# A two-phase transformer kernel on one core: output stored in three pieces at the end, the second pair's x loaded later, a wait moved to its first use

## The chip, the cores and the metric

One core of a Trainium2 chip runs the whole program. TensorE (PE) multiplies, VectorE (DVE) and ScalarE (ACT) move and split results, GpSimd (POOL) sorts indices and issues some loads, SyncE (SP) issues most DMAs. The metric is the device time of one launch in microseconds; lower is better.

## The reference

128 sequences ("batches") of 64 tokens by 1024 channels. Each has an id out of 16, which picks its mixing matrix and its 1024x1024 weight.

```python
def _L0_cond_ref(x, weights, condition):
    W = weights[condition]
    return jnp.einsum('bct,bcd->bdt', x, W)
# _L0_attn_ref: qkv = x @ Wqkv + bqkv; softmax(q k^T * scale) @ v; @ Wo + bo   (one head, d = 256, 64 tokens)
# _L0_cond2_ref: w = weight[adapter_ids]; jnp.einsum('bsi,boi->bso', x, w)
# _L0_ffn_ref: hidden @ W.T + b + top-1 of four LoRA ranks (8, 16, 32, 64), by a softmax gate
x = x + _L0_attn_ref(_L0_cond_ref(x, L0_cond_weights, itok_B_0_15), L0_attn_Wqkv, ...)
x = x + _L0_ffn_ref(_L0_cond2_ref(x, itok_B_0_15, L0_cond2_weight), L0_ffn_W, ...)
```

## The kernel before, in words

All products are made in fp16 with the operands split into a high and a low half ("hi" made by ACT, "lo" by DVE), three matmuls for one. The program has two phases, and each engine has its own list of instructions, written out by hand and tied to the others by semaphores.

**Phase A** (0 to about 810 us) is the attention. It works on pairs of batches; a step `a_step(i, q)` handles one pair, four steps make one turn `i`, and four batches make a group, whose output product is added to x in the ring `xr`. While TensorE works on a pair it has the next pair's projection (`z_part`, L1168 of the profile) as filler between the dependent products. In a step it issues, in this order: filler part 0 and 1; the products of z with the mixing matrix (into `qkps`, L1125 to L1127); filler 2 and 3; output products of the group before (`out_products`); the scores (it waits for `qkl` of DVE, L949); and so on. In steps (0, 0) and (0, 1) there is no group before, so there are no output products: ACT and DVE use those places to split chunks 8 to 11, the output weights `wo` (`chunk_hi`, `chunk_lo`, L646 and L894).

**The start.** SP issues, one after the other on one queue: the ids, pair 0's x, projection weight chunks 0 and 1, the biases, chunks 2 to 4, pair 1's x (512 KB, L385), then, after a wait for the ids, chunk 5, the first mixing matrices (`load_mix`), chunks 6 and 7, and after these the first unit of the second weights and more. ACT splits chunks 0 to 7 in order, with `mix_hi(0, 0)` behind chunk 5 and `x_hi(0, 1)` behind chunk 6; DVE does the same with the low halves. TensorE multiplies pair 0 with chunk after chunk (`z_part(0, 0, range(K), start_up=True)`), waiting for each chunk's low half. Meanwhile POOL sorts the ids (`find_segments`, L527 to L536); its result goes through TensorE in `sort_keys` (L1142), behind pair 0's projection.

**A wait between two steps.** Between `a_step(0, 1)` and `a_step(0, 2)` TensorE waits for all of chunks 0 to 11 (`s_wl` at `K + 4`) and for the sorted rows to be copied out of PSUM (`s_sort`). The first product that reads the output weights is in `out_products(0, 0, [0])` in `a_step(0, 2)`, behind filler 2 and 3.

**Phase B** (to the end) is the second layer. Batches are read in sorted order, each chunk `m` of 128 output channels is made by `ffn` (L1299, L1301, L1308, L1309) and added into the ring by DVE (`residual`, L920 and L924), which counts `s_res` up by one per chunk. Eight chunks of four batches make an output group. **The end:** when the last group's eight chunks are done, `store_out(IB - 1, 1)` issues four DMAs (L449), one for each batch, 256 KB each; SP then waits for all stores.

Of the kernel before, what the change touches and what calls it, by code (L numbers as in the profile page):

```python
# [26 lines left out]
S = 64  # L27
T = 1024
K = T // P
# [6 lines left out]
BT = K * S  # L36
PT2 = 2 * BT
GR = 2 * PT2
# [4 lines left out]
TS = 4  # L43
PIECES = ((0, T), (T, T + T // 2), (T + T // 2, 2 * T))
NPC = len(PIECES)

SX = 16.0
SZ = 4.0
# [14 lines left out]
def wait(eng, sem, i, a, b):  # L63

    if isinstance(i, int):
        if a * i + b > 0:
            eng.wait_ge(sem, a * i + b)
    else:
        assert a + b > 0, "the first looped step would wait for nothing: peel it"
        eng.wait_ge(sem, a * i + b)  # L70


def build(nc, NB, x_in, ids_in, wc_in, wqkv_in, wo_in, w2_in, w_in, ag_in, bl_in, bias_in, gb_in, out, x1, ws):
# [3 lines left out]
    NSL, GB, IB = NP, GA, IA  # L77
# [4 lines left out]
    FA = 8 * GA  # L82

    ctx = ExitStack()
    with ctx:
# [3 lines left out]
        def sem(name):  # L89
            return ctx.enter_context(nc.semaphore(name))  # L90
# [110 lines left out]
        S_OWN, S_SLOT, S_COUNT, S_UPTO, S_KEYS, S_ROWKEYS, S_SEGMENTS = 3, 10, 11, 12, 23, 24, 40  # L201
# [14 lines left out]
        s_wh, s_wl = sem("weight_hi_made"), sem("weight_lo_made")  # L216
        s_cst, s_pm0, s_zero = sem("constants_made"), sem("pool_memsets"), sem("zeros_made")
        s_bq = sem("scaled_biases")
        s_sort, s_sp = sem("sort_step"), sem("sort_products")
        s_order = sem("order_ready")  # L220
        s_x, s_slots = [sem("x_even_loaded"), sem("x_odd_loaded")], sem("first_slots_loaded")
        s_st = [sem("x1_even_stored"), sem("x1_odd_stored")]
        s_last = sem("x1_last_stored")
        s_out = [sem("out_even_stored"), sem("out_odd_stored")]
# [11 lines left out]
        s_f, s_ft, s_res = sem("out_chunk_done"), sem("residual_biased"), sem("out_chunk_residual")  # L236
# [32 lines left out]
        def group_cols(g, lo=0, n=GR):  # L269

            return xr[:, bass.ds((g % RING) * GR + lo, n)]
# [44 lines left out]
        def _(sp):  # L316
# [5 lines left out]
            def load_mix(i, q):  # L322

                n = q % 4

                wait(sp, s_wcl, i, 4, q - 3)
                sp.sem_inc(s_turn_sp, 1)
                for b in range(2):
                    e = sp.value_load(idr_i[0:1, bass.ds(8 * i + 2 * q + b, 1)], min_val=0, max_val=NC - 1)
                    dst = wcf[b * S:(b + 1) * S, n, :].rearrange("p (t d) -> p t d", t=2)[:, :, b * S:(b + 1) * S]  # L330
                    src = wc_in[bass.ds(e, 1), :, :, :].rearrange("a c t d -> (a c) t d")
                    sp.dma_start(dst, src).then_inc(s_wc[n], 16)

            def load_chunk(n):
                src, dst, _, _ = chunks[n]
                sp.dma_start(dst, src).then_inc(s_chunk[n], 16)
# [8 lines left out]
            def load_unit(i, q):  # L345

                if isinstance(i, int) and 4 * i + q >= UNITS_A:
                    n = 4 * i + q - UNITS_A
                    src = w_in[:, n * UNIT:(n + 1) * UNIT]
                else:  # L350
                    src = w2_in[bass.ds(i, 1), :, q * UNIT:(q + 1) * UNIT].rearrange("a p n -> (a p) n")
                sp.dma_start(stage[:, q % 2, :], src).then_inc(s_unit[q % 2], 16)
# [6 lines left out]
            def unit_turn(i, q, load=True):  # L359

                wait(sp, s_wul, i, 4 * NPC, NPC * (q - 1))
                sp.sem_inc(s_turn_sp, 1)
# [7 lines left out]
            def batches(i, u):  # L370

                return [sp.value_load(order[0:1, bass.ds(SRC + 4 * (2 * i + u) + b, 1)], min_val=0, max_val=NB - 1)
                        for b in range(4)]
# [8 lines left out]
            sp.dma_start(bias[:, :], bias_in).then_inc(s_bias, 16)  # L382
            for n in range(2, 5):
                load_chunk(n)
            sp.dma_start(group_cols(0, PT2, PT2), x_in[0, :, PT2:GR]).then_inc(s_x[0], 16)  # L385
            sp.wait_ge(s_ids, 32)
            sp.wait_ge(s_zero, 1)
            load_chunk(5)
            load_mix(0, 0)
            for n in range(6, K):  # L390
                load_chunk(n)
            load_mix(0, 1)
            for n in range(2):
                sp.sem_inc(s_us[n], 16)
# [49 lines left out]
            def store_out(i, u):  # L444
                rs = batches(i, u)
                wait(sp, s_res, i, 16, FA + 8 * (u + 1))
                sp.sem_inc(s_turn_sp, 1)
                for b, r in enumerate(rs):
                    sp.dma_start(out[bass.ds(r, 1), :, :].rearrange("a p n -> (a p) n"),  # L449
                                 group_cols(2 * i + u, b * BT, BT)).then_inc(s_out[u], 16)  # L450
# [8 lines left out]
            def body_b(i, first=False, last=False):  # L459
                for u in range(2):  # L460
                    if not last:
                        rs = batches(i + 1, u)
                        wait(sp, s_out[u], i, 64, 0)
                        sp.sem_inc(s_turn_sp, 1)
                        wait(sp, s_x[u], i, 64, 16 * IA + 64 * u)
                        sp.sem_inc(s_turn_sp, 1)
                        load_slots(i + 1, u, rs)
                    if first and u == 1:
                        for q in range(2, 4):
                            sp.wait_ge(s_wul, NPC * (UNITS_A + q - 1))  # L470
                            load_unit(IA, q)
                    if u == 1:
                        store_out(i, 0)
                    elif not first:
                        store_out(i - 1, 1)
# [2 lines left out]
            with sp.Fori(1, IB - 1) as i:  # L478
                body_b(i)
            body_b(IB - 1, last=True)  # L480
            store_out(IB - 1, 1)
            for u in range(2):
                sp.wait_ge(s_out[u], 64 * IB)


        @block.gpsimd
# [141 lines left out]
        def _(act):  # L628
            Copy, Iden = ACT.Copy, ACT.Identity

            def x_hi(i, q, phase_b=False):

                x_ready(act, i, q, phase_b)
                for b in range(2):
                    last = nc.scalar.activation(split_view(q, b, 0), batch_view(i, q, b), Copy, scale=SX)  # L635
                last.then_inc(s_xh, 1)

            def mix_hi(i, q):
                wait(act, s_wc[q % 4], i, 32, 32 * (q // 4 + 1))
                wait(act, s_u, i, 4, q - 1)  # L640
                nc.scalar.activation(wch[:, q % 2, :], wcf[:, q % 4, :], Copy, scale=SC).then_inc(s_wch, 1)
# [7 lines left out]
            x_hi(0, 0)  # L649
            for n in range(K):  # L650
                chunk_hi(n)
                if n == 5:
                    mix_hi(0, 0)
                if n == 6:
                    x_hi(0, 1)

            def unit_hi(i, q, pieces, final=None):

# [123 lines left out]
            def b_step(i, q, first=False, last=False):  # L782
# [15 lines left out]
                if first and q < 2:  # L798
                    unit_hi(IA, 2 * q, range(NPC), 2 * q)
                if not (last and q == 3):  # L800
                    x_hi(i, q + 1, phase_b=True)
                y_set(i, q, 2)
                if first and q < 2:
                    unit_hi(IA, 2 * q + 1, range(NPC), 2 * q + 1)
                y_set(i, q, 3)
# [21 lines left out]
        def _(dve):  # L827
# [40 lines left out]
            def unit_lo(i, q, pieces, final=None):  # L868

                for c in pieces:  # L870
                    wait(dve, s_wuh, i, 4 * NPC, NPC * q + c + 1)
                    lo, hi = PIECES[c]
# [4 lines left out]
            def x_lo(i, q, b, phase_b=False):  # L877

                x_ready(dve, i, q, phase_b)
                wait(dve, s_xh, i, 4, (NP if phase_b else 0) + q + 1)  # L880
                e = v.scalar_tensor_tensor(out=split_view(q, b, 1), in0=batch_view(i, q, b), scalar=SX,  # L881
                                           in1=split_view(q, b, 0), op0=ALU.mult, op1=ALU.subtract)
                if b == 1:
                    e.then_inc(s_xl, 1)

            def mix_lo(i, q):
                wait(dve, s_wch, i, 4, q + 1)
                v.scalar_tensor_tensor(out=wcl[:, q % 2, :], in0=wcf[:, q % 4, :], scalar=SC, in1=wch[:, q % 2, :],
                                       op0=ALU.mult, op1=ALU.subtract).then_inc(s_wcl, 1)
# [10 lines left out]
            for n in range(K):  # L900
                chunk_lo(n)
                if n == 0:
                    link(dve_copy(2, UPTO, trps[0:NC, 0:1]))
                if n == 5:
                    mix_lo(0, 0)
                if n == 6:
                    for b in range(2):
                        x_lo(0, 1, b)

            def residual(i, u, ms, phase_b=False):  # L910

# [163 lines left out]
            def b_step(i, q, first=False, last=False):  # L1075
# [11 lines left out]
                if first and q < 2:  # L1087
                    unit_lo(IA, 2 * q, range(NPC), 2 * q)
                if j == 0 and before:
# [28 lines left out]
        def _(pe):  # L1118
# [55 lines left out]
            def out_products(i, u, ms):  # L1174

                wait(pe, s_ol, i, 4, 2 * u + 2)
                for m in ms:
                    wait(pe, s_res, i, 16, 8 * u + m - 1)
                    c = slice(m * P, (m + 1) * P)
                    three(wops[m % 2][:, 0:2 * P],  # L1180
                          [(wo_h[:, d, c], wo_l[:, d, c], oh[:, u, d, :], ol[:, u, d, :]) for d in range(2)]
                          ).then_inc(s_f, 1)
# [59 lines left out]
            a_step(0, 0)  # L1242
            sort_rows()
            a_step(0, 1)
            pe.wait_ge(s_wl, K + 4)
            pe.wait_ge(s_sort, S_SEGMENTS + 1)
            a_step(0, 2)
            a_step(0, 3)
            with pe.Fori(1, IA - 1) as i:
# [144 lines left out]
```

## Time and profile before

| | us |
|---|---|
| median of 3 runs (2295.94 to 2296.12) | 2296.03 |
| profiled execution, its own time | 2296.87 |
| its span (first to last instruction) | 2295.2 |
| TensorE busy | 2251.0 (98%) |
| VectorE / ScalarE busy | 1238.0 / 953.9 |

Times in the profile are counted from the start of the span. Matmuls are pipelined: a row's end lies past the start of the next one. An idle time in brackets is that of the engine before the row, with what ended it. The time between the span and the execution's own time, 1.67 us, lies around the span.

### The profile page before, as it was taken

To read this page: it belongs to the slowest core of one execution; us is meant where nothing else is said; L and a number is where in the kernel's file an instruction comes from. 1 tells how busy PE (TensorE), PEld (TensorE's weight loads), DVE (VectorE), ACT (ScalarE), POOL (GpSimd) and SP (SyncE) were. 2 spreads that over 40 slices of the span, in tenths; PEclk is the share of its full clock that TensorE was granted. 3 is DMA by queue.
4 is the path that set the end of the run, shared out by engine and by line. 5 is a ranking of instruction groups with operands and counts; after the bars stand their busy time and mean duration, and the time that the engine had idled before them with its cause. 6 is when DMAs were issued, how large, how long until landed. Compare 5 with 4: busy or idle time off the path is not lost.

```text
span 2295.2 us, 73807 instructions
## 1 busy us (share of the span) xinstructions
PE 2251.0 (98%) x28506; PEld 1753.5 (76%) x28506; DVE 1238.0 (54%) x3438; ACT 953.9 (42%) x2461; POOL 61.6 (3%) x128
## 2 busy tenths in 40 slices
PE   7999999999999879999999999999999999999998
PEld 4777777777777578887878787878787878787876
DVE  7777777777777753444344434443444344434443
ACT  5776777667776642222222222222222222222221
POOL 4000000000000000000000000000000000000000
PEclk9999999999999999999999999999999999999999
DMA  7668777677677742131123132113215132331303
GB/s 286 250 256 303 266 275 286 259 279 278 247 278 261 282 162 112 39 130 57 53 97 130 57 128 95 57 57 129 94 57 201 41 111 72 115 112 39 130 20 111
DMA packets 108960, 356.46 MB, mean 155 GB/s; under 512 B 27600, under 2 KB 28752, under 8 KB 79184
## 3 DMA queue, kind: packets, MB, share of 16 engines
q1 hardware_dynamic: 97584, 279.84, 33.7%
q0 software_dynamic: 10112, 72.36, 8.5%
q8 instruction: 184, 3.01, 0.5%
q10 hardware_dynamic: 1056, 1.05, 0.1%
q14 instruction: 24, 0.20, 0.0%
HBM read 218.99 MB, written 134.22 MB: 154 GB/s over the span
## 4 chain that ended last, share of the span: by engine, by line
PE 95%; DMA 2%; DVE 1%; issue 1%; SPq 0%; ACT 0%; POOL 0%; DVEq 0%; ACTq 0%; POOLq 0%
PE bank L1168 21%; PE bank L1299 19%; PE bank L1270 19%; PE bank L1272 10%; PE bank L1301 10%; PE bank L1125 4%; PE bank L1126 4%; PE bank L1127 4%; PE bank L1281 1%; PE bank L1308 1%; PE bank L1309 1%; DMA stage<-w_in 1%; PE bank L1283 1%; DMA x<-xr 1%; DVE wf L874 0%
## 5 line engine op out<-in xcount | busy, mean ns | idle before, releaser
L1270 PE MATMUL bank<-xs,w 128*128 128x128 f16 x8192 | 627.9, 220 | 9.4 <-DVE xs L881 9.4
L1168 PE MATMUL bank<-w,xs 128*128 128x384 f16 x3072 | 552.9, 327 | 4.4 <-DVE w L894 4.4
L1270 PEld LDWEIGHTS bank<-xs,w 128*128 128x128 f16 x8192 | 480.9, 98 | 11.3 <-issue 9.9
L1299 PE MATMUL bank<-y,wf 128*128 128x512 f16 x2048 | 483.8, 379 | 0.8 <-DVE xr L924 0.8
L763 ACT ACTIVATE zh<-bank 128x256 f32<-128x256 f32 x256 | 97.7, 382 | 779.7 <-PE bank L1272 776.9
L1168 PEld LDWEIGHTS bank<-w,xs 128*128 128x128 f16 x3072 | 290.5, 98 | 164.8 <-DVE w L894 2.6
L1272 PE MATMUL bank<-xs,w 128*128 128x64 f16 x8192 | 407.3, 193 | 0.0
L920 DVE SCALAR_TENSOR_TENSOR xr<-bank,xr 128x256 f32 (+1 forms) x256 | 108.8, 425 | 432.5 <-PE bank L1309 387.5
L1299 PEld LDWEIGHTS bank<-y,wf 128*128 128x128 f16 x2048 | 197.0, 98 | 186.5 <-DVE xr L924 1.1
L1272 PEld LDWEIGHTS bank<-xs,w 128*128 128x128 f16 x8192 | 337.3, 98 | 0.0
L1301 PE MATMUL bank<-y,wf 128*128 128x256 f16 x2048 | 265.3, 273 | 0.0
L1301 PEld LDWEIGHTS bank<-y,wf 128*128 128x128 f16 x2048 | 200.4, 98 | 77.8
L1013 DVE SCALAR_TENSOR_TENSOR zl<-bank,zh 128x256 f32<-128x256 f32 x256 | 108.0, 422 | 250.0 <-ACT zh L763 250.0
L924 DVE SCALAR_TENSOR_TENSOR xr<-bank,xr 128x256 f32 (+1 forms) x512 | 216.2, 423 | 48.7 <-PE bank L1127 39.1
L678 ACT ACTIVATE xr<-xr,bias (+1 forms) x512 | 237.8, 503 | 2.8 <-DVE xr L924 2.8
L765 ACT CAST y<-zl 128x256 f16<-128x256 f32 x256 | 103.6, 405 | 220.9 <-DVE zl L1013 220.9
L881 DVE SCALAR_TENSOR_TENSOR xs<-xr,xs 128x512 f16<-128x512 f16 (+1 forms) x256 | 170.5, 687 | 33.2 <-ACT xs L635 25.6
L874 DVE SCALAR_TENSOR_TENSOR wf<-stage,wf 128x512 f16<-128x512 f32 (+1 forms) x204 | 170.4, 865 | 7.6 <-ACT wf L665 7.6
L1017 DVE TENSOR_TENSOR y<-zl,y 128x256 f16<-128x256 f32 x256 | 108.8, 425 | 120.6 <-ACT y L765 120.6
L665 ACT ACTIVATE wf<-stage 128x512 f16<-128x512 f32 (+1 forms) x204 | 151.2, 784 | 5.4 <-DMA stage<-w_in 5.4
L635 ACT ACTIVATE xs<-xr 128x512 f16 (+1 forms) x256 | 145.8, 616 | 7.2 <-DMA xr<-x_in 5.4
L1125 PE MATMUL bank<-oh,w 128*128 128x256 f16 x512 | 140.2, 274 | 2.8 <-DVE ol L986 2.6
(158 smaller groups left out, 2087.1 us busy)
## 6 DMA issues: line engine op xcount, KB each, us to landing
stage<-w_in SPq DMA_DIRECT2D x68, 1024.0 KB, 8.9
w<-ws POOLq DMA_DIRECT2D x68, 1024.0 KB, 6.6
ws<-wf SPq DMA_DIRECT2D x64, 1024.0 KB, 6.9
out<-xr SPq DMA_DIRECT2D x128, 256.0 KB, 2.3
xr<-x_in SPq DMA_DIRECT2D x31, 1024.0 KB, 8.0
x<-xr SPq DMA_DIRECT2D x31, 1024.0 KB, 4.4
xr<-x SPq DMA_DIRECT2D x124, 256.0 KB, 3.5
wcf<-wc_in SPq DMA_DIRECT2D x128, 32.0 KB, 4.5
```

What stands on the lines that cost most here:

```text
L635: last = nc.scalar.activation(split_view(q, b, 0), batch_view(i, q, b), Copy, scale=SX)
L665: nc.scalar.activation(unit_halves(q, final)[0][:, lo:hi], stage[:, q % 2, lo:hi], Copy, scale=SW).then_inc(s_wuh, 1)
L678: nc.scalar.activation(ring, ring, Iden, bias=bias[:, b0 + m:b0 + m + 1]).then_inc(s_ft, 1)
L874: v.scalar_tensor_tensor(out=low[:, lo:hi], in0=stage[:, q % 2, lo:hi], scalar=SW, in1=high[:, lo:hi], op0=ALU.mult, op1=ALU.subtract).the ...
L881: e = v.scalar_tensor_tensor(out=split_view(q, b, 1), in0=batch_view(i, q, b), scalar=SX, in1=split_view(q, b, 0), op0=ALU.mult, op1=ALU.s ...
L924: v.scalar_tensor_tensor(out=ring, in0=src[m % 2][:, 0:2 * P].rearrange("p (b s) -> p b s", b=4), scalar=scale, in1=ring, op0=ALU.mult, op ...
L1125: mm(dst, ah, bh, start=(k == 0), stop=False)
L1168: e = mm(zps[q % 2][h][:, 0:384], lhs, rhs[:, k, h * 384:(h + 1) * 384], start=(k == 0 and lhs is a and rhs is wq_h), stop=(k == K - 1 and ...
L1270: mm(both, hi[:, k, c], x_k, start=(k == 0), stop=False)
L1272: e = mm(y_m[:, at], lo[:, k, c], x_pair[:, k, at], start=False, stop=(k == K - 1))
L1299: mm(fps[m % 2][:, :], wf_h[:, k, c], yhl[:, u, k, :], start=(k == 0), stop=False)
L1301: mm(fps[m % 2][:, 0:2 * P], wf_l[:, k, c], yh[:, u, k, :], start=False, stop=False)
```

## The change

Three edits in code that is unrolled, outside the loops. One: the last group's output is stored in three pieces, chunks 0 to 3, 4 and 5, 6 and 7, each as soon as its chunks are done, four DMAs for a piece; a DMA of the last piece moves 128 partitions of 512 bytes, 64 KB. Two: pair 1's x is issued behind projection chunk 7, and ACT and DVE split it, and the first mixing matrices, behind chunk 7. Three: TensorE's two waits between the steps stand in `out_products`, ahead of the first output product.

```diff
+TAIL = ((0, 4), (4, 6), (6, 8))
@@ SP, start
             for n in range(2, 5):
                 load_chunk(n)
-            sp.dma_start(group_cols(0, PT2, PT2), x_in[0, :, PT2:GR]).then_inc(s_x[0], 16)
             sp.wait_ge(s_ids, 32)
             sp.wait_ge(s_zero, 1)
             load_chunk(5)
             load_mix(0, 0)
             for n in range(6, K):
                 load_chunk(n)
+            sp.dma_start(group_cols(0, PT2, PT2), x_in[0, :, PT2:GR]).then_inc(s_x[0], 16)
             load_mix(0, 1)
@@ SP, end
-            store_out(IB - 1, 1)
-            for u in range(2):
-                sp.wait_ge(s_out[u], 64 * IB)
+            rs = batches(IB - 1, 1)
+            for lo, hi in TAIL:
+                sp.wait_ge(s_res, FA + 16 * IB - K + hi)
+                for b, r in enumerate(rs):
+                    sp.dma_start(out[bass.ds(r, 1), :, lo * S:hi * S].rearrange("a p n -> (a p) n"),
+                                 group_cols(GB - 1, b * BT + lo * S, (hi - lo) * S)).then_inc(s_out[1], 16)
+            sp.wait_ge(s_out[0], 64 * IB)
+            sp.wait_ge(s_out[1], 64 * (IB - 1 + len(TAIL)))
@@ ACT, start (DVE the same with mix_lo and x_lo)
             for n in range(K):
                 chunk_hi(n)
-                if n == 5:
-                    mix_hi(0, 0)
-                if n == 6:
-                    x_hi(0, 1)
+            mix_hi(0, 0)
+            x_hi(0, 1)
@@ TensorE
             def out_products(i, u, ms):
                 wait(pe, s_ol, i, 4, 2 * u + 2)
+                if isinstance(i, int) and i == 0 and u == 0 and 0 in ms:
+                    pe.wait_ge(s_wl, K + 4)
+                    pe.wait_ge(s_sort, S_SEGMENTS + 1)
@@
             a_step(0, 1)
-            pe.wait_ge(s_wl, K + 4)
-            pe.wait_ge(s_sort, S_SEGMENTS + 1)
             a_step(0, 2)
```

Of TensorE, the start of `a_step(0, 2)`, before. `weight_lo_made` is `s_wl` and `sort_step` is `s_sort`:

```order
L1168 MATMUL bank<-w,xs 128x384 [waits x_lo,z_lo,sort_step,weight_lo_made]
L1168 MATMUL bank<-w,xs 128x384 x11
L1125 MATMUL bank<-wch,zh 128x128 [waits mix_lo,z_lo]
```

The same place and the first output product, 15 rows further on, after the change:

```order
L1170 MATMUL bank<-w,xs 128x384 [waits z_lo,x_lo]
L1170 MATMUL bank<-w,xs 128x384 x11
L1127 MATMUL bank<-wch,zh 128x128 [waits mix_lo,z_lo]
...
L1170 MATMUL bank<-w,xs 128x384 x12
L1127 MATMUL bank<-oh,w 128x256 [waits sort_step,weight_lo_made,o_lo]
```

The wait moved behind 24 matmuls of the projection and the 12 of the mixing.

Of ScalarE, the start, from projection chunk 5 on, before (`w<-w` is a chunk's high half, `wch` the mixing matrices, `xs` pair 1's x):

```order
L646 ACTIVATE w<-w 128x768 [waits chunk5_loaded]
L641 ACTIVATE wch<-wcf 128x256 [waits mix0_loaded]
L646 ACTIVATE w<-w 128x768 [waits chunk6_loaded]
L635 ACTIVATE xs<-xr 128x8x64 [waits x_even_loaded]
L635 ACTIVATE xs<-xr 128x8x64
L646 ACTIVATE w<-w 128x768 [waits chunk7_loaded]
```

And after the change:

```order
L652 ACTIVATE w<-w 128x768 [waits chunk5_loaded]
L652 ACTIVATE w<-w 128x768 [waits chunk6_loaded]
L652 ACTIVATE w<-w 128x768 [waits chunk7_loaded]
L647 ACTIVATE wch<-wcf 128x256 [waits mix0_loaded]
L641 ACTIVATE xs<-xr 128x8x64 [waits x_even_loaded]
L641 ACTIVATE xs<-xr 128x8x64
```

The same six instructions; the three chunks come first.

## Rows read from the trace of the kernel before

**Rows 1.** The page: shares of the chain that ended last.
```profile
PE 95%; DMA 2%; DVE 1%; issue 1%; SPq 0%; ACT 0%; POOL 0%; DVEq 0%; ACTq 0%; POOLq 0%
```

**Rows 2.** Waits, first 60 us: engine, line, whom for: us, times, longest.
```profile
PE bank L1168 <- DVE w L894: 4.4, 2, 2.3
```

**Rows 3.** Timeline, weight loads, the start: start, duration us, engine, line, operation, count [idle].
```profile
15.60 0.15 PEld L1168 LDWEIGHTS bank<-w,xs 128*128 128x128 f16 x1 [0.17 <-issue]
15.91 4.38 PEld L1168 LDWEIGHTS bank<-w,xs 128*128 128x128 f16 x27 [0.17 <-issue]
...
20.45 0.81 PEld L1168 LDWEIGHTS bank<-w,xs 128*128 128x128 f16 x6 [0.16 <-DVE w L894]
```

**Rows 4.** Timeline, the start, of ScalarE, VectorE and GpSimd.
```profile
15.08 0.84 ACT L646 ACTIVATE w<-w 128x768 f16<-128x768 f32 x1 [1.63 <-DMA w<-wqkv_in]
...
17.00 1.13 ACT L635 ACTIVATE xs<-xr 128x512 f16<-128x512 f32 x2
...
18.24 1.29 DVE L881 SCALAR_TENSOR_TENSOR xs<-xr,xs 128x512 f16<-128x512 f32 x2
19.45 0.95 DVE L894 SCALAR_TENSOR_TENSOR w<-w 128x768 f16<-128x768 f32 x1
20.55 0.33 POOL L536 TENSOR_SCALAR wf<-ident,per_c 16x16 f32<-16x16 f32 x1
```

**Rows 5.** Timeline of SP's issues, the start.
```profile
10.06 1.07 SPq L336 DMA_DIRECT2D w<-wqkv_in  x2
```

**Rows 6.** DMA issues of 5.9:6.0, then of 10.5:10.9 us: count, KB each, us to landing.
```profile
xr<-x_in SPq DMA_DIRECT2D x1, 512.0 KB, 8.0
...
w<-wqkv_in SPq DMA_DIRECT2D x2, 384.0 KB, 6.4
```

**Rows 7.** Windows: stretch, length, busy of each engine, clock, DMA share, GB/s.
```profile
16.00:17.00 1.00, 1.00 (x8) 0.61 (x7) 1.00 (x2) 0.98 (x2) 0.96 (x1) 1.00 1.06 395
```

**Rows 8.** Timeline, `a_step(0, 1)` into `a_step(0, 2)`: TensorE, ScalarE, VectorE.
```profile
45.18 0.22 PE L1127 MATMUL bank<-uh,zl 128*128 128x128 f16 x1
47.68 2.12 PE L1168 MATMUL bank<-w,xs 128*128 128x384 f16 x12 [2.28 <-DVE w L894]
...
52.92 0.22 PE L1125 MATMUL bank<-qkh 128*128 128x128 f16 x1
46.87 1.59 ACT L665 ACTIVATE wf<-stage 128x1024 f16<-128x1024 f32 x2
50.51 1.14 ACT L701 ACTIVATE qkh<-bank,biasq 128x128 f16<-128x128 f32 x4 [2.05 <-PE bank L1127]
46.94 0.68 DVE L894 SCALAR_TENSOR_TENSOR w<-w 128x512 f16<-128x512 f32 x1
48.06 1.82 DVE L874 SCALAR_TENSOR_TENSOR wf<-stage,wf 128x1024 f16<-128x1024 f32 x2
51.69 1.13 DVE L949 SCALAR_TENSOR_TENSOR qkl<-bank,biasq,qkh 128x128 f16<-128x128 f32 x4 [1.81 <-ACT qkh L701]
```

**Rows 9.** Chain of waits, start of phase B: start, us, what.
```profile
802.50 12.96 DMA x<-xr
```

**Rows 10.** Timeline, the end: chunk 6 added; SP's four issues, then the fourth alone.
```profile
2286.68 0.42 DVE L924 SCALAR_TENSOR_TENSOR xr<-bank,xr 128x256 f32<-128x256 f32 x1
...
2290.20 2.27 SPq L449 DMA_DIRECT2D out<-xr  x4
2292.13 0.34 SPq L449 DMA_DIRECT2D out<-xr  x1
```

**Rows 11.** Landing of the first and the fourth of these.
```profile
DMA to landing us min/median/max: 2.3/2.3/2.3
...
DMA to landing us min/median/max: 2.6/2.6/2.6
```

**Rows 12.** Landing of all 128 output stores, then of the 128 mixing loads.
```profile
DMA to landing us min/median/max: 2.0/2.3/6.6
...
DMA to landing us min/median/max: 2.0/4.5/11.4
```

More of the change, by code:

```diff
@@ L903, in _ @@
                     link(dve_copy(2, UPTO, trps[0:NC, 0:1]))
[L904 to L908, printed above, removed]
+            mix_lo(0, 0)
+            for b in range(2):
+                x_lo(0, 1, b)
             def residual(i, u, ms, phase_b=False):
```

## The prediction

> **What bounds the kernel now.** I read the page's chain of waits first: 95% of what ended last is TensorE [rows 1], so a part of the program is worth something only where TensorE sits idle or where work stands before its first or behind its last matmul. Then the waits of TensorE over the first 60 us: the one line the change speaks to is the projection (L1168), which waited for VectorE's chunk halves twice, 4.4 us in all, the longest 2.3 us [rows 2]; the other of the two ended before the first matmul and is not touched. Asked for 60 to 730 us, the same view has no row for TensorE: in the looped part it never waits, and ScalarE and VectorE wait for it. So what is won before 60 us arrives at the end of phase A in full, unless the start of phase B, where loads and stores stand in the chain [rows 9], takes it. Last I read the end, where nothing but the four stores runs [rows 10, 11]. The change touches three stretches, each worth a few microseconds at most.
>
> **Part 1, the moved wait.** TensorE's last matmul of `a_step(0, 1)` starts at 45.18 and the next at 47.68, with 2.28 us idle, ended by VectorE's half of chunk 11 at 46.94 + 0.68 = 47.62 [rows 8]. The matmul behind the wait needs none of it: it reads chunks 0 to 7, and pair 3's x has been split for a while. With the wait in front of the output products, TensorE starts it at once, 2.3 to 2.4 us sooner (2.28 idle, or start to start 2.50 less the pitch of a small matmul). The wait itself is met at its new place: 36 matmuls later is about 50 us by the new clock, and chunk 11 is ready at 47.62 as before. Queued behind the new wait are the first output product and the scores; neither is held.
>
> What is late next is the hidden part. The mixing product is now done about 2.4 us sooner, near 48.1, but ScalarE is in a stage unit from 46.87 to 48.46 and VectorE in the same unit's low half from 48.06 to 49.88 [rows 8]. Neither moves, because both follow the output of pair 1 (`oh`, `ol`), which doesn't depend on the wait. ScalarE was idle 2.05 us before `qkh` and VectorE 1.81 us before `qkl` [rows 8]: that is all they can give. `qkl` then starts at 49.88 in place of 51.69, and its 1.13 us end at 51.0 in place of 52.8. The scores started at 52.92 without idle time [rows 8]; TensorE could reach them at 52.92 - 2.4 = 50.5, but waits there till 51.0 or 51.1, some 0.5 to 0.6 us. So of 2.4 us 1.8 to 1.95 stay; I take 1.85. Ends: 1.5 if a further link of that step is also VectorE's, 2.4 if nothing is. Behind this step the regime is that of the loop, in which TensorE does not wait, so the 1.85 stays.
>
> **Part 2, pair 1's x behind the chunks.** At first sight this clears chunks 5 to 7 by 512 KB of queue. At 395 GB/s [rows 7] that is 1.3 us; chunk 5, for which ScalarE waited 1.63 us until 15.08 [rows 4], comes at about 13.8. With the two steps of mixing and x out of the way too, chunk 7 is split by ScalarE by 16.8 or so (its load landed at about 10.6 + 6.4 = 17.0 before [rows 5, 6], less 1.3 is 15.7, and one pass of 0.84 behind chunk 6's) and by VectorE by 17.8, where it was 20.40 (19.45 + 0.95) [rows 4]. But TensorE was not waiting for that. Up to 15.91 it starts a projection matmul every 0.31 us (15.60 to 15.91), then 27 in 4.38 us, 0.16 each, without a gap, and only before chunk 7's six does it wait, for 0.16 us [rows 3]. The granted clock reads 1.00 in the microsecond behind that step in pace [rows 7]. TensorE's start is set by chunk 0, which does not move. So this part is worth 0.16 us, and I take 0.15. Ends: 0 if the next bound is the same, which is POOL's sorting: its last step ends at 20.88 (20.55 + 0.33) [rows 4], and TensorE needs it behind the projection, then at 21.3. That leaves 0.4 us of cover; POOL's small steps take longer beside a busy VectorE, but VectorE is through with this stretch sooner, so I expect it no later.
>
> The price of the move is pair 1's x. It was issued at 5.95 and landed 8.0 us later, at 14.0 [rows 6]. Behind the chunks it has the same bytes ahead of it as chunk 7 had together with itself, so it lands when chunk 7 did, at about 17.0 [rows 5, 6]. ScalarE takes 1.13 and VectorE 1.29 [rows 4]: 19.5. TensorE wants it when the projection of pair 0 is done, at 21.3 or later: 1.8 us of cover, so it costs nothing. All that stands behind it on the queue sees the same number of bytes ahead of it; SP issues the same DMAs, one of 0.44 us later, and the mixing loads and units behind it don't lose more than that, which the queue's backlog hides.
>
> **Part 3, the store in pieces.** Only the last piece counts. Chunk 6 is added at 2287.10, 3.1 us before the last chunk's store is issued, and chunk 5, which releases the second piece, as much again before that; SP needs 2.27 us for four issues [rows 10], and so is free in time. The last piece has four issues as before: they start at 2290.20, the fourth at 2292.13 [rows 10], and none of that gets shorter. What changes is that the fourth carries 64 KB and has 192 KB less of its own and no backlog ahead. Its landing took 2.6 us, the first one's 2.3, since that had nothing before it [rows 11]. From 2.3, 192 KB fewer at 395 GB/s [rows 7] are 0.5 us less: 1.8, a gain of 0.8. By the other rows the least of 128 output stores of 256 KB landed in 2.0, and the least of 128 mixing loads of 32 KB in 2.0 as well [rows 12], which speaks against any landing much under 2.0: a gain of 0.6. I take 0.7. Ends: 0.3 (512-byte pieces go slowly) and 1.1 (2.0 - 0.5 = 1.5).
>
> The Trainium skill bears on this (page "DMA: Bandwidth & Descriptors", section "Anatomy of one DMA"): most of a DMA's time is a fixed cost of about 2.0 us for completion, and the bytes come on top. It fits that a 32 KB load and a 256 KB store share their least time; the first store's 2.3 lies below its 2.6 for 256 KB. By that page, which gives the figures for GpSimd's path, 64 KB would land in about 2.15 and the piece would give 0.45; the sum would then be 2.45 instead of 2.7.
>
> **The sum.** 1.85 + 0.15 + 0.7 = 2.7 us. The profiled execution took 2296.87 with 1.67 around its span of 2295.2; less 2.7 that is 2294.2. It stands 0.84 above the median of the runs, so the runs should show 2296.03 - 2.7 = 2293.3. A measurement of this kernel can tell about 0.2%, 4.6 us, from no change, so this is a gain on the right side that counts as none.
>
> **Rivals.**
> *The gain of phase A is lost where phase B begins.* There the chain goes through a store of `x` that took 12.96 us to land [rows 9], in a crowd of transfers. If these fall otherwise against each other, by one 1 MB transfer, that is 2.6 us (at 395 GB/s). For it: transfers, not TensorE, set that stretch. Against: every one of them is released by work that has moved by the same amount. Lost in full, 0.7 remains: 2295.3. Chance 0.1.
> *Slower.* The same place, with two more 1 MB transfers ahead of that store: +5.2 - 2.7 = +2.5, 2298.5. It decides from 2.7 us on, that is from a little over one transfer. Nothing in the change adds bytes there, chance 0.04. A late x in part 2 would need to land 1.8 us later than reckoned before it costs, and 4.5 us later to make the kernel slower.
> *TensorE's pace rises sooner in the start.* Then TensorE stands waiting for chunk 7 until 20.40 in the kernel before, and the change takes this away until POOL's 20.88 binds: 0.5 to 0.7 more, 2292.7. It needs the slow stretch before 15.91 [rows 3] to be shorter in the timed runs than in this one. Chance 0.1. The Trainium skill (page "TensorE: Matmul & The Clock Gate", section on the clock gate) says that the number of matmuls in the slow stretch differs from run to run; the spread of three runs, 0.18 us, speaks against much of it.
> *Everything at its upper end:* 2.4 + 0.3 + 1.1, and one gap between the first two issues of the end that goes too, 0.4: 4.2, 2291.8. Chance 0.06.
> *The moved wait does nothing,* since VectorE sets the pace of that step all through. Then the scores would start at 52.9 still, 0.85 in all, 2295.2. Against it stands VectorE's own idle time of 1.81 [rows 8]. Chance 0.05.
>
> **How the numbers follow.** Forecast 2293.3 with 0.65; its own range, by the ends of the three parts, 2292.3 to 2294.3. To hold 8 in 10 I take in the sooner pace and most of the upper end, and the lower part of the lost gain: 2291.9 to 2294.9. Faster by over 0.2% needs 4.6 us, above the upper end: 0.04. Slower by over 0.2% needs more than the slower rival: 0.02. Within 0.2%: 0.94.
>
> **What would show it.** Right: no idle time of TensorE before the projection at 45.2, a new one of about 0.5 us before the scores, which start near 51.0; chunk 7's wait gone and pair 0's projection ending 0.15 us sooner; pair 1's x landing near 17; the last four stores landing in some 1.8 to 2.1 us and the end 0.7 us nearer to the last VectorE row; phase B's first matmul some 2.0 us sooner. Wrong: idle time before pair 1's projection, a wait at the first output product, a `sort_keys` held by POOL, or a stretch of 770 to 850 us that is longer than before.

## The result, and the profile after

| | before | changed |
|---|---|---|
| median of 16 runs | 2296.51 us (2295.26 to 2298.89) | 2291.99 us (2291.01 to 2292.54) |
| ratio of the times, 95% interval | | 0.9978 (0.9971 to 0.9986) |
| span of the profiled execution | 2295.2 | 2290.9 |

The changed kernel takes 4.5 us less (3.2 to 6.7 by the interval), where 2.7 were forecast. The time lies in the range, but the kernel is faster by 0.22%, and to "by over 0.2%" I gave 0.04. I cut both traces at four landmarks: TensorE's first projection matmul, the scores of step (0, 2), the start of VectorE's last addition, and the end.

| stretch | before | changed | difference |
|---|---|---|---|
| start of the span to the first projection matmul | 11.48 | 11.01 | -0.47 |
| from there to the scores of step (0, 2) | 41.44 | 40.09 | -1.35 |
| from there to the start of the last addition | 2236.58 | 2235.62 | -0.96 |
| from there to the end | 5.72 | 4.17 | -1.55 |

The differences add up to 4.3 us.

**The start.** Waits of the changed kernel over the first 60 us (engine, line, whom for: us, times, longest):

```profile
PE bank L1170 <- DVE w L898: 2.1, 1, 2.1
...
PE bank L1127 <- DVE qkl L951: 1.2, 3, 0.4
```

The 2.3 us of [rows 2] are gone: the projection waits for chunk halves once, before its first matmul. The scores wait three times, for `qkl`; before, they waited twice (0.9 us in all). The step itself, timeline of TensorE, ScalarE and VectorE, to be read beside [rows 8]:

```profile
45.30 0.22 PE L1129 MATMUL bank<-uh,zl 128*128 128x128 f16 x1
45.36 2.11 PE L1170 MATMUL bank<-w,xs 128*128 128x384 f16 x12
...
51.10 0.23 PE L1127 MATMUL bank<-qkh 128*128 128x128 f16 x1 [0.35 <-DVE qkl L951]
47.01 1.59 ACT L669 ACTIVATE wf<-stage 128x1024 f16<-128x1024 f32 x2
48.47 1.16 ACT L705 ACTIVATE qkh<-bank,biasq 128x128 f16<-128x128 f32 x4
48.19 1.81 DVE L878 SCALAR_TENSOR_TENSOR wf<-stage,wf 128x1024 f16<-128x1024 f32 x2
49.92 1.12 DVE L951 SCALAR_TENSOR_TENSOR qkl<-bank,biasq,qkh 128x128 f16<-128x128 f32 x4
```

TensorE's next projection follows without idle time, ScalarE and VectorE have none left before `qkh` and `qkl`, and TensorE has a new idle time of 0.35 us before the scores. Counted from the last matmul of the step before (45.18 to 52.92 before, 45.30 to 51.10 now), the scores come 1.94 us sooner. The whole stretch gained only 1.35 us, because TensorE kept its slow pace longer in this execution. Its weight loads, one for each projection matmul, are now (compare [rows 3]):

```profile
16.40 0.15 PEld L1170 LDWEIGHTS bank<-w,xs 128*128 128x128 f16 x1 [0.17 <-DVE w L898]
16.72 4.66 PEld L1170 LDWEIGHTS bank<-w,xs 128*128 128x128 f16 x29 [0.17 <-issue]
```

Of pair 0's 48 matmuls 19 (48 less 29) come 0.32 us apart, and in the profile before it were 15 (48 less the 27 and 6 of [rows 3]). The others come 0.16 us apart. I call the first kind slow matmuls below.

**The end.** Timeline and landings of the changed kernel:

```profile
2286.72 0.42 DVE L926 SCALAR_TENSOR_TENSOR xr<-bank,xr 128x256 f32<-128x256 f32 x1
...
2287.30 1.91 SPq L486 DMA_DIRECT2D out<-xr  x4
```
```profile
L486 SPq DMA_DIRECT2D out<-xr x12: 340/340/343, 2276.1 to 2288.9; - x12
...
DMA to landing us min/median/max: 1.5/1.5/1.9
```

The last addition starts 0.58 us before the first issue (0.70 in the kernel before). The four issues take 1.91 us where they took 2.27 [rows 10], since the longer gap behind the first is not in the last piece. The last store lands in 1.5 us where it took 2.6 [rows 11]. These three, 0.12, 0.36 and 1.1 us, make up the 1.55.

**Phase B's beginning.** Chain of waits of the changed kernel, then windows of it and of the kernel before (stretch, length, busy of five engines, granted clock, DMA share, GB/s):

```profile
801.79 10.78 DMA x<-xr
```
```profile
796.00:798.00 2.00, 2.00 (x12) 1.39 (x10) 0.80 (x2) 0.00 (x0) 0.00 (x0) 0.50 1.09 421
...
804.00:808.00 4.00, 3.06 (x40) 3.07 (x41) 0.80 (x2) 0.00 (x0) 0.00 (x0) 0.65 1.00 375
808.00:812.00 4.00, 4.00 (x92) 4.00 (x91) 0.85 (x2) 0.79 (x2) 0.00 (x0) 0.92 0.85 324
```
```profile
796.00:798.00 2.00, 1.81 (x16) 1.45 (x17) 0.77 (x3) 1.39 (x4) 0.00 (x0) 1.00 0.69 264
...
804.00:808.00 4.00, 2.36 (x29) 2.37 (x30) 1.29 (x2) 0.08 (x1) 0.00 (x0) 0.56 1.00 411
808.00:812.00 4.00, 4.00 (x62) 4.00 (x59) 0.42 (x1) 0.54 (x2) 0.00 (x0) 0.58 1.01 365
```

The store of x that took 12.96 us [rows 9] took 10.78 here. TensorE's granted clock falls to 0.5 (1.2 GHz) at other times. In the changed kernel it does so once more, at 796 to 798 us, with an idle time of 2.64 us that ended at 794.00. Behind TensorE's idle time at 802 to 804 us it falls in both, but the changed kernel is nearly back by 808 to 812 us (0.92), and the one before is not (0.58). Whether the 0.96 us of this stretch belong to the change is what the experiments had to tell.

### The profile page after: what moved, and what is told of

The parts are those of the page before. It is cut to its first block, busy times and chain, and to the rows that moved or that the text cites. A ratio compares the mean times of both kernels' runs of the same rounds, so it can differ in the third digit from the quotient of the medians.

```text
span 2290.9 us, 73830 instructions
## 1 busy us (share of the span) xinstructions
PE 2252.0 (98%) x28506; PEld 1753.9 (77%) x28506; DVE 1237.3 (54%) x3438; ACT 955.0 (42%) x2461; POOL 61.3 (3%) x128
## 4 chain that ended last, share of the span: by engine, by line
PE 95%; DMA 1%; DVE 1%; issue 1%; SPq 0%; ACT 0%; POOL 0%; DVEq 0%; ACTq 0%; POOLq 0%
PE bank L1170 21%; PE bank L1302 19%; PE bank L1273 19%; PE bank L1275 10%; PE bank L1304 10%; PE bank L1127 4%; PE bank L1129 4%; PE bank L1128 4%; PE bank L1284 1%; PE bank L1312 1%; PE bank L1311 1%; DMA stage<-w_in 1%; PE bank L1286 1%; DMA x<-xr 0%; DVE wf L878 0%
```

## The experiments

Times are compared with 25 to 33 runs of the kernel before on the same chip; their medians were 2296.53 to 2297.15. From every profile I read the same landmarks (us). "Projection" is here the first weight load of pair 0's projection, and the column "last load to scores" is the later part of "projection to scores", from the last of its 48 weight loads on. "Slow" counts the slow matmuls of pair 0, to within one, since the pace can change in the middle of one.

| kernel | pair 1's x | slow | projection to scores | last load to scores | scores to last addition | end | median us |
|---|---|---|---|---|---|---|---|
| before | early | 15 | 41.47 | 31.75 | 2236.58 | 5.72 | 2296.51 |
| e0_same | early | 12 | 41.34 | 31.74 | 2235.92 | 5.73 | 2296.79 |
| e1_wait_only | early | 19 | 40.14 | 29.80 | 2235.54 | 5.73 | 2293.88 |
| e14_wait_again | early | 12 | 39.59 | 29.81 | 2236.62 | 5.73 | 2293.85 |
| e2_x_only | late | 18 | 41.89 | 31.75 | 2236.65 | 5.71 | 2295.99 |
| e3_tail_only | early | 19 | 42.09 | 31.75 | 2236.16 | 4.18 | 2295.21 |
| e15_tail_again | early | 14 | 41.50 | 31.76 | 2235.93 | 4.18 | 2295.44 |
| e17_wait_tail | early | 16 | 39.69 | 29.83 | 2236.07 | 4.18 | 2292.20 |
| changed | late | 19 | 40.12 | 29.81 | 2235.62 | 4.17 | 2291.99 |
| e16_changed_again | late | 10 | 38.70 | 29.83 | 2236.63 | 4.18 | 2292.21 |
| e6_last_one | late | 14 | 39.36 | 29.82 | 2235.83 | 4.12 | 2291.90 |
| e7_two_queues | late | 16 | 39.78 | 29.82 | 2236.04 | 3.38 | 2290.87 |
| e8_warm | late | 11 | 38.89 | 29.82 | 2237.28 | 4.19 | 2292.38 |
| e9_warm_no_x | early | 17 | 39.79 | 29.82 | 2239.51 | 4.19 | 2294.35 |
| e10_spin_x | late | 0 | 38.28 | 30.77 | 2235.33 | 4.20 | 2291.38 |
| e11_spin_no_x | early | 0 | 39.31 | 29.83 | 2235.33 | 4.18 | 2292.65 |
| e12_all | late | 0 | 37.06 | 29.55 | 2238.21 | 3.39 | 2290.99 |
| e13_sort_later | late | 20 | 39.20 | 28.77 | 2236.89 | 3.38 | 2290.51 |

**One part at a time.** e1 has only TensorE's part of the diff (the moved wait), e2 only the later load of pair 1's x with the new order on ScalarE and VectorE, e3 only `TAIL` and SP's end. e0 has none of it.

> Only the moved wait. Theory: it is worth 1.9 us in the trace by 52 us (scores of step (0, 2) start near 51.0, where they started at 52.92), and about 2 us in the times. The rival, that the changed kernel's gain at the start of phase B (0.96 us beyond the start and the end) was chance: here that stretch gives anything between -1.5 and +1.5. The other rival, that an earlier phase A makes the transition shorter by itself: it gives 1 us again, so about 3 us in the times.

Measured 2293.88, ratio 0.9988 (0.9979 to 0.9997). Its pace is that of e3 (19 slow matmuls each), so the two stretches compare directly: 42.09 - 40.14 = 1.95 us for the moved wait. The column "last load to scores" leaves the pace out and says the same. It is 31.74 to 31.76 us in the five profiles with the wait in its old place, and 29.80 to 29.83 in ten of those with the moved wait (all but e10, where TensorE waits for the sorting, and e12 and e13, where the sorting's products stand elsewhere). The difference is 1.94 us at any pace.

> Only pair 1's x behind the chunks, with both engines' orders. Theory: worth 0 to 0.2 us; TensorE's projection of pair 0 ends when its own pace lets it. TensorE changes from 0.32 to 0.16 us a matmul at 15.5 to 17 us. Rival: the queue order is worth the 1.3 us of loading, visible as pair 0's projection ending near 20.4 us.

Measured 2295.99, ratio 0.9995 (0.9986 to 1.0004): no difference that can be told. The rival falls. Pair 0's projection ends at 20.9, not near 20.4, though it began 1.1 us sooner than in the profile before; from the first to the last weight load it takes 10.14 us, against 9.72. With 18 slow matmuls the stretch takes 41.89, against 42.09 for e3 with 19; one slow matmul costs 0.16, so nothing is left for the order.

> Only the store in three pieces. Theory after the first comparison: the distance from the last VectorE row's start to the end of the span falls from 5.7 to 4.2 us (landing of the last store 1.5 in place of 2.6, the 0.36 us gap between the first two issues gone, the first issue 0.1 sooner), 1.5 us in the times too. Rival by the prediction: 0.7 us.

Measured 2295.21, ratio 0.9994 (0.9985 to 1.0003); the end takes 4.18 us where it took 5.72. So the 1.5 us are the tail's, and not the 0.7 of the prediction.

> The kernel before once more, unchanged. It shows what one profiled execution differs from another by: theory, less than 0.2 us from the start to 52.9 us once TensorE's change of pace is allowed for, and 1 us or more between 760 and 850 us, where loads, stores and TensorE's pace set the time. If that stretch repeats within 0.2 us, the 0.96 us that the changed kernel gained there belong to the change.

Measured 2296.79, ratio 1.0001 (0.9992 to 1.001). The unchanged kernel shows a span 1.7 us shorter than its first profile, 0.66 of it between the scores and the last addition and 0.89 before the projection, where the ids landed sooner. My 0.2 us for the start was too narrow, and the stretch between doesn't repeat within 0.2 us.

**The tail.** e6 and e7 are the changed kernel with

```diff
-TAIL = ((0, 4), (4, 6), (6, 8))
+TAIL = ((0, 4), (4, 6), (6, 7), (7, 8))        # e6
```
```diff
                 for b, r in enumerate(rs):
+                    if hi == K and b >= 2:          # e7
+                        continue
@@ ACT, at its end
+            act.wait_ge(s_res, FA + 16 * IB)
+            for b, r in zip((2, 3), rs):
+                act.dma_start(out[...], group_cols(...)).then_inc(s_out[1], 16)
```

> The changed kernel with four pieces: chunks 0 to 3, 4 and 5, 6, and 7 alone, so that a DMA of the last piece moves 32 KB in 256-byte rows. Theory: at 64 KB nearly all of the 1.5 us to landing is fixed, so halving the bytes gains less than 0.15 us; but the piece of chunk 6 needs SP for 1.9 us in the 2.8 us between chunks and doesn't hold up the last. Rival (bytes still count): 1.3 us or less to landing.

The last stores of 32 KB land in 1.5 us too, and the end takes 4.12: half the bytes give 0.05 us. At this size the landing hardly depends on the bytes. The first piece of the changed kernel still shows them, with 128 KB a store (count, size, us to landing):

```profile
out<-xr SPq DMA_DIRECT2D x4, 128.0 KB, 1.8
```

> The changed kernel, with two of the last piece's four stores issued by ScalarE. Theory: the four issues are 0.52 us apart on SP, so with two on each queue the last issue starts 1.05 us sooner, and the span ends 0.9 to 1.05 us nearer to the last VectorE row (4.2 before, about 3.2 now). Rival: the engines that move the data or the landing take the stores one after the other whatever the queue; no gain.

Measured 2290.87, ratio 0.9974 (0.9964 to 0.9984). Its end:

```profile
2286.19 0.42 DVE L935 SCALAR_TENSOR_TENSOR xr<-bank,xr 128x256 f32<-128x256 f32 x1
2286.78 0.86 SPq L488 DMA_DIRECT2D out<-xr  x2
2286.79 0.93 ACTq L835 DMA_DIRECT2D out<-xr  x2
```

Both queues issue at once; the end takes 3.38, 0.79 less. That is somewhat under the 0.9 expected, because ScalarE's stores land in 1.7 to 1.8 us, SP's in 1.6.

**TensorE's pace and the order of loading.** e8 to e11 put matmuls of a constant into a bank that nobody reads yet, ahead of and between the sorting's first products:

```diff
+            spin(12)          # e8, e9: 9
             sort_counts()
+            spin(5)           # e8, e9: 2
             sort_upto()
+            spin(7)           # e8, e9: 3
             z_part(0, 0, range(K), start_up=True)
```

> The changed kernel with 14 spare matmuls on TensorE ahead of pair 0's projection, so that its pace is high from the first of its 48 matmuls on (they write a bank nobody reads). Theory: with a fast TensorE the loading order matters: the projection follows VectorE's halves, chunk 7's being done near 17.1, and the next bound is POOL's sorting near 20.0; the scores of step (0, 2) start 1 to 1.7 us sooner against the first projection matmul than in the changed kernel (40.1 between them there). Rival: nothing is gained, since the sorting or another engine's chain holds the rest of the start.

> The same spare matmuls on the kernel with the wait and the tail changed but pair 1's x in its old place. Theory: now the old order costs: chunk 7's half comes at about 20.4 and TensorE waits for it, so this one gains 0.3 us or less over 40.1 us from the first projection matmul to the scores, and e8_warm is 0.8 to 1.4 us better. Rival: the order is worth nothing with a fast TensorE either; both within 0.2 us of each other.

The intent failed: the projection still began slow, with 11 and 17 slow matmuls. The spare matmuls left idle times of 0.5 to 1.3 us before and between the sorting's products. In e8 they never left the slow pace themselves (0.21 us apart, against 0.11 at the fast pace). In e9 they were fast from 6.5 us on and slow again after 8.7, and there alone the granted clock shows the slow stretch (behind the length, 6.00 us, come the busy times of five engines and then the clock, 0.50):

```profile
9.00:15.00 6.00, 5.17 (x19) 2.48 (x18) 5.03 (x7) 3.97 (x5) 3.89 (x7) 0.50 1.05 397
```

So these two don't compare the orders at one pace. Measured 2292.38 and 2294.35: e9 is 2.0 us slower than e8, more than expected, and 2.15 slower than e17, which has the same order without the spare matmuls. Its profile has the longest middle stretch of all, 2239.51 us, so most of this was not lost in the start.

The profiles give the price of the pace all the same. With the moved wait and x late, the stretch from projection to scores is nearly a line in the number of slow matmuls: 40.12 at 19, 39.78 at 16, 39.36 at 14, 38.89 at 11, 38.70 at 10, that is 0.158 us each. With x early, e17 and e1 lie on the same line (39.69 at 16, 40.14 at 19), but e14 lies 0.55 us above it (39.59 at 12, where the line gives about 39.04). There TensorE waits for chunk 7:

```profile
19.39 0.77 PEld L1168 LDWEIGHTS bank<-w,xs 128*128 128x128 f16 x6 [0.70 <-DVE w L894]
```

> The changed kernel with 24 spare matmuls, closer together than in e8_warm (12 before the sorting's first product, 5 between its two, 7 behind them), so that TensorE has no idle time over 1 us before the projection. Theory: if the projection then runs at 0.16 us a matmul from the start, it follows VectorE's chunk halves and is held by the end of POOL's sorting: 37.5 to 38.7 us from the first projection matmul to the scores of step (0, 2), against 38.9 with 11 slow matmuls in e8_warm and 40.1 with 19 in the changed kernel (0.155 us for each slow one).

> The same spare matmuls with pair 1's x in its old place (wait and tail as changed). Theory: the order of loading is worth nothing with 17 slow matmuls or more and something with fewer; at none or few, chunk 7's half (8.2 us behind chunk 0's in the old order) holds TensorE, so the scores come 39.2 to 39.6 us after the first projection matmul, 0.7 us or more later than in e10_spin_x. Rival: the same within 0.2 us.

Measured 2291.38 and 2292.65, both without a slow matmul. Weight loads of e10, and its `sort_keys`:

```profile
11.46 6.62 PEld L1170 LDWEIGHTS bank<-w,xs 128*128 128x128 f16 x42 [0.21 <-DVE w L898]
```
```profile
19.95 0.23 PE L1144 MATMUL bank<-wf,ones 16*16 16x32 f32 x2 [1.49 <-POOL wf L542]
```

and of e11:

```profile
16.09 0.76 PEld L1174 LDWEIGHTS bank<-w,xs 128*128 128x128 f16 x6 [0.71 <-DVE w L900]
17.29 0.76 PEld L1174 LDWEIGHTS bank<-w,xs 128*128 128x128 f16 x6 [0.44 <-DVE w L900]
19.52 0.77 PEld L1174 LDWEIGHTS bank<-w,xs 128*128 128x128 f16 x6 [1.46 <-DVE w L900]
```

With x early, a fast TensorE waits for chunks 5, 6 and 7; with x late it doesn't, and is held 1.49 us by POOL's sorting. The stretches are 38.28 and 39.31: the order is worth 1.03 us at a fast pace, 0.55 at 12 slow matmuls, and nothing at 16 to 19. (From the first to the last weight load it is 1.98 us at the fast pace; the sorting takes 0.94 of them back, 30.77 against 29.83 behind the last load.)

**A better version.** e13 is e7 with `sort_keys` behind filler 0 and 1 of step (0, 0) and `sort_rows` behind filler 2 and 3 of step (0, 1); e12 is that with the spare matmuls.

```diff
-            sort_keys()
             a_step(0, 0)
-            sort_rows()
             a_step(0, 1)
@@ a_step, TensorE (VectorE's copy of the rows behind mix_lo of step (0, 1))
                 zz(0, 1)
+                if isinstance(i, int) and i == 0 and q == 0:
+                    sort_keys()
...
                 oo(0)
+                if isinstance(i, int) and i == 0 and q == 1:
+                    sort_rows()
```

> The version that the experiments point to: the three changes, the last piece's stores on two queues, the spare matmuls, and the sorting's products later (sort_keys behind the first two filler parts of step (0, 0), sort_rows behind filler 2 and 3 of step (0, 1)), so that TensorE doesn't wait for POOL. Theory: 0.77 us from the tail, 0.5 us from TensorE's wait for the sorted rows, 1.5 to 2.5 us from the pace: 2288.0 to 2289.5 us, with the time from the start of phase B's loads on unchanged. Rival: what is won at the start is lost between 760 and 850 us.

> e12_all without the spare matmuls. Theory: 0.5 us less than e7_two_queues in the stretch to the scores of step (0, 2) (39.78 us there with 16 slow matmuls), 2290.4 in the times. Rival: VectorE's copy of the sorted rows, now in step (0, 1), costs the 0.4 us that TensorE wins.

e13, six runs: 2290.51 (2289.43 to 2291.61), ratio 0.9971 (0.9959 to 0.9983). Its stretch is 39.20 with 20 slow matmuls, where the line above gives 40.3: 1.1 us less, more than the 0.5 expected. Besides the wait for the sorted rows (0.5) TensorE waited 0.8 us for `qkl` where the changed kernel waited 1.2, and VectorE's copy cost nothing that shows. e12: 2290.99, ratio 0.9972 (0.9962 to 0.9982). That is outside the 2288.0 to 2289.5 expected. It has the shortest start of all, 37.06, and lost it again behind 760 us, as its rival had it; its waits of TensorE between 760 and 860 us are led by

```profile
PE bank L1292 <- DVE xs L894: 10.9, 3, 6.3
```

against 8.4 us in the changed kernel. Both are 1.0 to 1.5 us below the changed kernel's median, about as much as e7; the intervals don't rank them.

**What was open: does the middle stretch belong to the change?** e14, e15 and e16 are e1, e3 and the changed kernel once more; e17 is the changed kernel without the x part.

> e1_wait_only once more. From the scores of step (0, 2) to the last addition it took 2235.54 us then. If that stretch belongs to the moved wait, it is 2235.5 to 2235.8 again, and the times fall by 2.8 us again. If it is chance, it lies anywhere in 2235.3 to 2237.3, and the times of both runs together come nearer to 2.0.

> e3_tail_only once more, without the moved wait. That stretch took 2235.92 to 2236.65 us in the four profiles without the moved wait. If it belongs to the wait, it is above 2235.9 again; if it is chance, it can be below too. The end: 4.2 us from the last addition's start, as before.

> The changed kernel once more. The start to the scores by TensorE's pace (39.3 to 40.1 us), the end 4.2 us. If the stretch between belongs to the change, it is 2235.6 to 2235.8 again; if it is chance, it lies anywhere in 2235.3 to 2237.3. Times about 2292.

> The changed kernel with pair 1's x in its old place (the wait and the tail alone). Theory: the loading order is worth nothing at 16 slow matmuls or more and up to 0.4 us at 12, so the times are within 0.5 us of the changed kernel's, 2292.0 to 2292.5. Rival: the x part is worth its 0.7 us of e2_x_only, so 2292.7.

The same kernels gave 2235.54 and then 2236.62, and 2235.62 and then 2236.63. So a difference of a microsecond in the middle stretch is chance. On average it is 2236.25 us in the five profiles with the old wait and 2236.05 in the seven with the moved wait and no other change to the start but the loading order. A difference of a few tenths can't be excluded by so few. The three longest, e8, e9 and e12, all have spare matmuls; e10 and e11 have them too, and the shortest stretch. Cut finer, from the scores to VectorE's half of z at 765 to 771 us it is 717.56 to 717.59 us in sixteen of the eighteen profiles (717.78 and 717.65 in e8 and e9); all other differences come behind that, where stores and loads crowd and the granted clock falls. The times repeated: 2293.85 for the wait (2293.88 in e1), 2295.44 for the tail (2295.21), 2292.21 for the changed kernel (2291.99). e17's 2292.20 equals e16's 2292.21, so the times show nothing for the order of loading (e2's 0.7 us lie within its interval), though e16's profile ran with 10 slow matmuls:

```profile
13.26 6.11 PEld L1170 LDWEIGHTS bank<-w,xs 128*128 128x128 f16 x38 [0.16 <-issue]
```

## Why the prediction was right or wrong

The kernel gained 4.5 us where 2.7 were forecast. Of the three terms the moved wait (1.85) and the order of loading (0.15) were right, the one for the stores at the end (0.7) was half of what came, and about 1 us of the gain is in no trace.

**Part 1, right.** The moved wait gives 1.94 us in the traces where 1.85 were taken, and every link is as reckoned: VectorE's unit, not the wait, sets the scores now. The half microsecond of new idle time is 0.35 by the row, where the matmul before it is counted to its end.

**Part 2, right in size and in its reason.** The new order is worth nothing at the pace of these two profiles. x landed at 10.4 + 6.5 = 16.9 us (17.0 forecast), the cover of 1.8 us held, and POOL was done at 20.0, sooner, not later. The rival of a sooner pace had the right mechanism, and its 0.5 to 0.7 us was met at 12 slow matmuls (0.55); with none it is 1.03. What was wrong is that I took the pace of one execution for the kernel's. Profiles without spare matmuls have 10 to 20 slow ones, 1.6 us of difference that belongs to no edit, and the spread of three runs, which I held against the rival, told nothing of it. The granted clock reads 1.00 in that stretch in every profile but e9's, so it doesn't show the slow pace. The Trainium skill (page "TensorE: Matmul & The Clock Gate", section on the clock gate) gives 1.2 GHz for a cold array, which makes an estimated 0.32 us for the 384 columns of one matmul, and says that the number of cold matmuls differs from run to run. The traces agree with both: the slow pitch is 0.32 us, and the same code had 12 and 15 (before), 12 and 19 (e14, e1), 10 and 19 (e16, changed). I had given too little weight to it.

**Part 3, the step that failed.** The term for the stores at the end was 0.7 us and measures 1.5. It failed in two places. The last store was to land in 1.8 to 2.0 us and landed in 1.5, which is 1.1 us gained in place of 0.7; and the issues of the last piece, "none of that gets shorter", got 0.36 us shorter. "Which speaks against any landing much under 2.0" was wrong. The least of 128 stores of 256 KB and the least of 128 loads of 32 KB were both 2.0, and I took their agreement for a floor, though neither row has a small store with nothing else running. The reckoning by bytes was short too. From 2.3 us it took 0.5 off for 192 KB less; a first store of 256 KB lands in 2.3, 128 KB in 1.7 to 1.9, 64 KB in 1.5, which is 0.8 off. So the landing is the 1.5 that I had as the bound (2.0 - 0.5) and put outside the value taken. Of the rest I had the 0.36 for the gap behind the first issue only in the rival at the upper end, and the 0.12 before it nowhere. The gap has not gone from the kernel. It stands in the first piece now (0.89 us from the first issue to the second, then 0.52 to 0.55), where it costs nothing; why the first of these issues has it is not shown. The Trainium skill's figure (page "DMA: Bandwidth & Descriptors", section "Anatomy of one DMA") would have made it worse: the estimate from it was about 2.15 us for 64 KB, and the page gives it for GpSimd's path. SP's stores took 1.5.

**Why the gain passed 0.2%.** With 1.94 and 1.5 the sum is about 3.5 us, 0.15%, and the forecast "within 0.2%" would still have held. The times say 4.5, and 4.7 in e16. The parts alone give as much: 2.8 and 3.0 for the wait (e1, e14), 1.5 and 1.4 for the tail (e3, e15), and 4.7 for both (e17). The tail's gain is the same in trace and times, but 0.9 us or more of the wait's gain is not found in its trace. The interval of e1 (0.7 to 4.8 us) holds the traced 1.94, but it came out so twice, so chance is not a good account of it. The times say where more of it lies: in the slower executions. Against the kernel before, the lower quartile falls by 2.1 us in e1 and 2.6 in e14, nearer to the trace, and the upper one by 3.2 and 3.3. The quartiles lie 0.9 and 1.3 us apart in e1 and e14, and 1.9 to 2.0 in the kernel before. With the late x alone (e2) they are close together as well, 0.6. Both profiles of the kernel before are of executions (2296.87 and 2295.19 us) below its upper quartile of 2297.6 or more, so no trace shows what its slower executions lose. That stays open.

**Rivals.** That the gain is lost at the beginning of phase B did not happen. The stretch does differ by a microsecond from execution to execution, about as the rival had it, but no loss goes with the change. That the moved wait does nothing is refuted by the 1.94 us. That the time lies near the upper end (2291.99, where that rival has 2291.8) is partly luck: its tail term was the right one (1.1 and 0.4), its 2.4 for the wait was not, and the unexplained 0.9 us fills the place.

## What to carry to other kernels

Put a wait in front of the first instruction that needs it. Read what that is worth not from the wait's own idle time (2.28 us here) but from the idle time of the engines that are next in the chain (1.81, and 1.94 was measured). For a kernel's last stores, count fixed landing, number of issues on one queue, and bytes apart: here small last pieces gave 1.1 us of landing, and a second queue 0.8 more, while halving 64 KB gave 0.05. Before charging a microsecond to an edit, take a second profile of the kernel that has not been changed, and look for a pair of landmarks between which the repeats agree: from the last weight load to the scores they agreed within 0.03 us, where the whole stretch varied by a microsecond.

## What the runs showed of the hardware that was not expected

A store of 64 KB from SP with nothing else running lands 1.5 us behind its issue, one of 32 KB as well, one of 128 KB in 1.7 to 1.9 (first piece of the changed kernel), one of 256 KB in 2.3 (the first of four). Two issues on one queue stand 0.52 us apart. SP and ScalarE issue side by side: two stores each in 0.86 and 0.93 us, where SP alone took 1.91 for four. In e9 TensorE's projection began at half pace although spare matmuls had run at full pace less than 2 us before, with idle times of 1.26 and 0.83 us between. In e10 and e11, with no idle time over 0.6 us, it began at full pace; these also had more spare matmuls, so the two causes are not told apart.
